# A state-space layer on one core: scaling C per head and adding the product across chunks onto the bank of the in-chunk product

## The chip, the cores and the metric

The kernel runs on one core of one Trainium2 chip. The metric is the device time of one execution in microseconds (us). Of the kernel before, three runs gave 3358.08, 3359.11 and 3360.46 us; the median is 3359.11 us.

## The reference

Input: 4 sequences of 512 tokens with 512 features, float32. After a layer norm, a projection gives for each token a gate and an x of 8192 features each (128 heads of 64), a B and a C of 8 groups with 128 features, and a step dt per head. B, C and x pass a causal convolution over 4 tokens and a silu. The state-space part, for head h with its group's B and C, cut into chunks (the reference uses 32 tokens, the kernel 128, which gives the same result), with `cum` the running sum of dt times A inside a chunk:

```
scores[i,j] = (C_i . B_j) * exp(cum_i - cum_j) * dt_j      for j <= i
y_intra_i   = sum_j scores[i,j] * x_j
y_inter_i   = (C_i * exp(cum_i)) . prev                     prev: state at the chunk's start
y           = y_intra + y_inter + D * x
```

The state at a chunk's end is the old one times exp(cum at the end), plus the sum of decayed outer products of B and x. Then y is multiplied by silu(gate), divided by the root mean square over each group's 1024 features, projected back to 512 features and normed; a router with 8 low-rank experts follows, and a second residual.

## The kernel before

**Tiling.** A unit is one group of heads of one sequence: 8 groups by 4 sequences, 32 units. A unit has 8 pairs, and a pair is two heads of 64 features, laid on the 128 partitions: head 0 on partitions 0 to 63, head 1 on 64 to 127. So there are 256 pairs.
**Stages and order.** Each engine runs its own list of instructions, written out by hand: a loop over slots k = 0 to 256 in each engine's block, with semaphores between them. In slot k TensorE does `project` x of pair k+2 (L587, 12 records of 512 columns), `within(k)` (L612), `turn(k+1)` (L598: x of the next pair is transposed into bank pW), in one slot of four a projection of the next unit's B or C (slots 3 and 4 of a unit's 8), in some slots small steps of the feed-forward part or of softplus, `output(k-1)` (L657, 12 records of 512 columns), `across(k)` (L623), at a unit's first slot `sum_squares` (L671), `project` the gate of pair k+2 (L587), and `carry(k+1)` (L636: the chunk states of the next pair into pW).

**Around the change.** `within` makes y_intra transposed, features on partitions, tokens in columns: per chunk and head one product, x of 64 features as weights, 128 tokens of scores S moving, into that head's half of bank pY. `across(k)` makes, per chunk but the first, one product with the state `prev` of both heads (128 columns) as weights and C moving, into bank pW. The decay comes after: on VectorE `inherit(k)` (L1193) multiplies pW by EC, which holds exp(cum), for head 0 on partitions 0 to 63 and for head 1 on 64 to 127, into `yi`; on GpSimd `sum_y` (L1565) adds `yi` to y. `skip` (L1183, VectorE) has made y from pY and D times x. Then `gate` (L1570, GpSimd), `hi` (L949, ScalarE), `lo` (L1574, GpSimd) and `output` in the next slot.

VectorE's order in a slot: `advance(k)` (L1145 copies the first chunk's state from pW, L1150 four steps; it releases `state_ok`), `scores(k+1)` (L1162, the masked scores times the decays, both in SBUF), `skip(k)`, `scale_x(k+1)` (L1175, xdt from pW), `convolve` x of pair k+2 (L1127, three steps), `inherit(k)`, then B or C convolutions, the feed-forward and softplus steps. GpSimd also makes xw (`weigh_x`, L1550) from xdt, for `carry`, and adds the squares (L1583).

`across` waits for `state_ok` and, since it writes pW, for xdt of the next pair. `carry` waits for `inherit` of the pair before, as it writes pW too. `turn(k+1)` waits for `state_ok` of pair k. `score` and `turn_b` use pY between pairs.

**Transfers.** All go by SP's queue: for pair q, EC is read from a scratch array in two transfers (`load_ec`, L441), each broadcast to the 64 partitions of a head, once `inherit` of the pair before is through. The other loads of the slot (weights, decays S) stand in the same list.

## Time and profile before

| what | value |
| --- | --- |
| median of three runs | 3359.11 us |
| the profiled execution, its own time | 3359.49 us |
| its span, first to last instruction | 3357.3 us |
| TensorE busy | 3281.5 us, 98% |
| VectorE busy | 2377.6 us, 71% |
| ScalarE busy | 2617.4 us, 78% |
| GpSimd busy | 1818.8 us, 54% |
| mean granted TensorE clock | 0.993 of full speed |

Busy is the time in which at least one instruction of that engine was running; TensorE's records overlap, so a group's mean duration times its count is more than its busy time. PE is TensorE, PEld its weight loads, DVE VectorE, ACT ScalarE, POOL GpSimd, SP the engine whose queue issues the transfers. L623 is line 623 of the kernel. A bracket at a row of a timeline gives the idle time ahead of it and what ended it.

### The profile page before, as it was taken

To read this page: it belongs to the slowest core of one execution; us is meant where nothing else is said; L and a number is where in the kernel's file an instruction comes from. 1 tells how busy PE (TensorE), PEld (TensorE's weight loads), DVE (VectorE), ACT (ScalarE), POOL (GpSimd) and SP (SyncE) were. 2 spreads that over 40 slices of the span, in tenths; PEclk is the share of its full clock that TensorE was granted. 3 is DMA by queue.
4 is the path that set the end of the run, shared out by engine and by line. 5 is a ranking of instruction groups with operands and counts; after the bars stand their busy time and mean duration, and the time that the engine had idled before them with its cause. 6 is when DMAs were issued, how large, how long until landed. Compare 5 with 4: busy or idle time off the path is not lost.

```text
span 3357.3 us, 58514 instructions
## 1 busy us (share of the span) xinstructions
PE 3281.5 (98%) x19408; PEld 2681.8 (80%) x19408; DVE 2377.6 (71%) x4138; ACT 2617.4 (78%) x5075; POOL 1818.8 (54%) x1613
## 2 busy tenths in 40 slices
PE   7999999999999999999999999999999999999996
PEld 5888888878878778888888878888788887788884
DVE  6767677777677766677677776777767777666665
ACT  7999999889777777777777767777877777777781
POOL 3777777776545545444445544455444455444453
PEclk9999999999999999999999999999999999999998
DMA  6777787767755555655665555566566565566660
GB/s 226 267 269 270 267 276 268 253 245 252 233 198 187 184 193 197 202 196 190 199 199 195 195 174 192 200 202 205 194 190 203 188 198 183 179 201 205 200 198 24
DMA packets 240168, 696.33 MB, mean 207 GB/s; under 512 B 29952, under 2 KB 67072, under 8 KB 239744
## 3 DMA queue, kind: packets, MB, share of 16 engines
q1 hardware_dynamic: 239872, 692.60, 61.7%
q8 instruction: 159, 2.61, 0.3%
q14 instruction: 137, 1.12, 0.1%
HBM read 577.13 MB, written 115.34 MB: 206 GB/s over the span
## 4 chain that ended last, share of the span: by engine, by line
PE 91%; DVE 6%; issue 1%; ACT 1%; DMA 0%; POOL 0%; DVEq 0%; POOLq 0%; SPq 0%; ACTq 0%
PE pA L587 44%; PE pO L657 21%; PE pY L612 7%; PE pW L623 5%; PE pW L636 5%; PE pW L598 4%; DVE conv L1127 1%; PE pA L758 1%; PE pY L681 1%; PE pW L671 1%; DVE prev L1150 0%; PE pO L758 0%; DVE wf L1371 0%; ACT S L910 0%; DVE raw L1340 0%
## 5 line engine op out<-in xcount | busy, mean ns | idle before, releaser
L587 PE MATMUL pA<-xT,Wc 128*128 128x512 f32 x6876 | 1726.5, 400 | 7.4 <-DVE xT L1240 3.8
L587 PEld LDWEIGHTS pA<-xT,Wc 128*128 128x128 f32 x6876 | 1251.3, 189 | 257.6 <-issue 5.4
L657 PE MATMUL pO<-Wo,gT 128*128 128x512 f32 x3072 | 778.6, 402 | 7.5 <-issue 6.1
L1127 DVE SCALAR_TENSOR_TENSOR conv<-pA,par,conv 128x511 f32<-128x511 f32 x954 | 711.7, 746 | 55.6 <-ACT conv L869 32.8
L657 PEld LDWEIGHTS pO<-Wo,gT 128*128 128x128 f32 x3072 | 567.4, 189 | 139.3 <-issue 20.7
L1565 POOL TENSOR_TENSOR y<-y,yi 128x384 f32<-128x384 f32 x256 | 266.4, 1041 | 719.1 <-DVE yi L1193 719.1
L910 ACT ACTIVATE S<-S,tok 128x128 f32<-128x128 f32 x2048 | 627.8, 389 | 8.3
L1550 POOL TENSOR_TENSOR xw<-xdt,tok 128x384 f32<-128x384 f32 x256 | 215.5, 842 | 476.2 <-DVE xdt L1175 476.1
L894 ACT ACTIVATE sgate<-pA 128x512 f32<-128x512 f32 x255 | 150.8, 591 | 403.8 <-POOL y L1570 403.4
L1162 DVE TENSOR_TENSOR S<-S,Gm 128x1024 f32<-128x1024 f32 x256 | 452.6, 1768 | 6.7 <-ACT S L917 6.7
L1574 POOL TENSOR_TENSOR gT<-y,gT 128x512 fp32r<-128x512 f32 x256 | 375.0, 1465 | 107.8 <-ACT gT L949 101.0
L1193 DVE TENSOR_TENSOR yi<-pW,EC 128x384 f32<-128x384 f32 x256 | 142.6, 557 | 352.8 <-PE pW L623 305.1
L1570 POOL TENSOR_TENSOR y<-y,sgate 128x512 f32<-128x512 f32 x256 | 332.6, 1299 | 37.0 <-POOL y L1565 0.4
L916 ACT ACT_TABLE_LOAD x256 | 328.4, 1283 | 4.6
L887 ACT ACT_TABLE_LOAD x256 | 328.4, 1283 | 4.6
L1583 POOL TENSOR_TENSOR ssq<-ssq,sq 128x512 f32<-128x512 f32 x222 | 317.7, 1431 | 2.1 <-ACT sq L961 2.1
L1183 DVE SCALAR_TENSOR_TENSOR y<-hsT,par,pY 128x512 f32<-128x512 f32 x256 | 190.8, 745 | 141.3 <-PE pY L612 140.5
L612 PEld LDWEIGHTS pY<-S,xdt 128*64 128x64 f32 x4096 | 218.3, 136 | 89.5 <-issue 65.5
L612 PE MATMUL pY<-S,xdt 128*64 128x128 f32 x4096 | 280.1, 279 | 0.0
L917 ACT ACTIVATE S<-S 128x1024 f32<-128x1024 f32 x256 | 267.3, 1044 | 0.0
L1145 DVE COPY prev<-pW 128x128 f32<-128x128 f32 x256 | 73.9, 289 | 265.8 <-PE pW L636 265.8
L1150 DVE SCALAR_TENSOR_TENSOR prev<-prev,cdec,pW 128x64 f32<-128x64 f32 x1024 | 242.1, 278 | 18.1
(185 smaller groups left out, 3617.9 us busy)
## 6 DMA issues: line engine op xcount, KB each, us to landing
Wc<-scratch_wc SPq DMA_DIRECT2D x432, 512.0 KB, 5.9
S<-scratch_cum SPq DMA_DIRECT2D x256, 512.0 KB, 4.5
Wo<-scratch_wo SPq DMA_DIRECT2D x192, 512.0 KB, 4.2
scratch_wc<-Wc SPq DMA_DIRECT2D x144, 512.0 KB, 4.4
EC<-scratch_ec SPq DMA_DIRECT2D x512, 96.0 KB, 2.9
scratch_wo<-Wo SPq DMA_DIRECT2D x64, 512.0 KB, 4.6
raw<-in_wc SPq DMA_DIRECT2D x73, 256.0 KB, 4.4
base<-in_wc SPq DMA_DIRECT2D x71, 256.0 KB, 4.2
```

Source lines behind the costliest of these rows:

```text
L587: mm = pe.matmul(bank_of[n][:, :], Wc[:, w % NW, wl, k, :], xT[:, (u // GROUPS) % 2, xl, k, :], start=(m == 0), stop=(m == 3 * KT - 1))
L612: mm = pe.matmul(pY[h * HD:(h + 1) * HD, c * P:(c + 1) * P], xdt[:, q % 2, c * P + h * HD:c * P + (h + 1) * HD], S[:, q % 3, h, c, :], sta ...
L657: mm = pe.matmul(pO[c][:, :], gT[:, gl, c * P:(c + 1) * P], Wo[:, q % NO, wl, :], start=(p == 0 and m == 0), stop=(p == XC - 1 and m == 2))
L887: act.activation(dst, conv[:, t % 2, :], ACT.Silu).then_inc(silued, 1)
L910: last = act.activation(S[:, q % 3, h, c, :], S[:, q % 3, h, c, :], ACT.Relu, bias=tok[:, b % 2, g, NEG, j:j + 1])
L916: act.activation(cdec[:, q % 4, :, :], cdec[:, q % 4, :, :], ACT.Exp, scale=-1.0).then_inc(cdec_ok, 1)
L917: act.activation(S[:, q % 3, :, :, :].rearrange("p h c i -> p (h c i)"), S[:, q % 3, :, :, :].rearrange("p h c i -> p (h c i)"), ACT.Exp, ...
L1127: ins = dve.scalar_tensor_tensor(out=conv[:, t % 2, s:], in0=bank_of[n][:, 0:SEQ - s], scalar=tap_of(kind, q, TAPS - 1 - s), in1=conv[:, t ...
L1162: dve.tensor_tensor(S[:, q % 3, :, :, :].rearrange("p h c i -> p h (c i)"), S[:, q % 3, :, :, :].rearrange("p h c i -> p h (c i)"), Gm[:, ...
L1570: pool.tensor_tensor(y[:, q % 2, :], y[:, q % 2, :], sgate[:, q % 2, :], ALU.mult).then_inc(g_ok, 1)
L1574: pool.tensor_tensor(gT[:, 1, :], y[:, q % 2, :], gT[:, 0, :].bitcast(F32), ALU.subtract).then_inc(g_lo, 1)
L1583: pool.tensor_tensor(ssq[:, :], ssq[:, :], sq[:, :], ALU.add).then_inc(ss_sum, 1)
```

## The change

`across(k)` now stands directly behind `within(k)`. It makes two products for each chunk but the first, one per head, each with the head's 64 columns of `prev` as weights and a C that has been multiplied by that head's decay, and adds them onto what `within` left in pY. EC now has, for each of two alternating buffers and each head, the decays on all 128 partitions; a new step `scale_c` on VectorE multiplies it in place by C. `inherit`, `sum_y` and the buffer `yi` are gone; `skip` waits for `across`.

```diff
-        EC = sb("EC", [P, (CH - 1) * P])
-        yi = sb("yi", [P, (CH - 1) * P])
+        EC = sb("EC", [P, 2, 2, (CH - 1) * P])
...
-                    if q > 0:
-                        sp.wait_ge(yi_ok, q)
+                    if q >= 2:
+                        sp.wait_ge(inter, q - 1)
                     for h in range(2):
                         row = q * 2 * CH + h * CH
-                        sp.dma_start(EC[h * HD:(h + 1) * HD, :],
-                                     dr["ec"][row + 1:row + CH, :].rearrange("h i -> (h i)").partition_broadcast(HD)
-                                     ).then_inc(ec_in, 16)
+                        sp.dma_start(EC[:, q % 2, h, :],
+                                     dr["ec"][row + 1:row + CH, :].rearrange("h i -> (h i)").partition_broadcast(P)
+                                     ).then_inc(ec_in[q % 2], 16)
...
                 load_ec(0)
+                load_ec(1)
...
-                    if is_pair(k + 1):
-                        load_ec(k + 1)
+                    if is_pair(k + 2):
+                        load_ec(k + 2)
...
-                                           S[:, q % 3, h, c, :], start=True, stop=True)
+                                           S[:, q % 3, h, c, :], start=(c == 0), stop=False)
...
                 def across(q):
+
+                    pe.wait_ge(ce_ok, q + 1)
                     pe.wait_ge(state_ok, q + 1)
-                    if is_pair(q + 1):
-                        pe.wait_ge(xdt_ok, q + 2)
-                    u = q // XC
                     for c in range(CH - 1):
-                        mm = pe.matmul(pW[:, c * P:(c + 1) * P], prev[:, c, :], CT[:, u % 2, (c + 1) * P:(c + 2) * P],
-                                       start=True, stop=True)
+                        for h in range(2):
+                            mm = pe.matmul(pY[h * HD:(h + 1) * HD, (c + 1) * P:(c + 2) * P],
+                                           prev[:, c, h * HD:(h + 1) * HD], EC[:, q % 2, h, c * P:(c + 1) * P],
+                                           start=False, stop=(c == CH - 2))
                     mm.then_inc(inter, 1)
 
                 def carry(q):
                     pe.wait_ge(xw_ok, q + 1)
-                    if q > 0:
-                        pe.wait_ge(yi_ok, q)
...
                 def sum_squares(u):
 
                     pe.wait_ge(ss_sum, (XC - 1) * (u + 1))
-                    if u == UNITS - 1:
-                        pe.wait_ge(yi_ok, NPAIR)
+                    if u < UNITS - 1:
+                        pe.wait_ge(xdt_ok, XC * (u + 1) + 2)
+                    else:
+                        pe.wait_ge(state_ok, NPAIR)
...
                     if is_pair(k):
                         within(k)
+                        across(k)
...
-                    if k >= NPAIR - 2 and is_pair(k):
-                        across(k)
...
-                    if k < NPAIR - 2:
-                        across(k)
...
-                            act.wait_ge(inter, XC * (q - 1))
+                            act.wait_ge(ce_ok, XC * (q - 1))
...
                 def skip(q):
-                    dve.wait_ge(intra, q + 1)
+                    dve.wait_ge(inter, q + 1)
...
-                def inherit(q):
-                    dve.wait_ge(inter, q + 1)
-                    if q > 0 and q % XC == 0:
-                        dve.wait_ge(ones_mm, q // XC)
-                    dve.wait_ge(ec_in, 32 * (q + 1))
-                    if q > 0:
-                        dve.wait_ge(y_sum, q)
-                    dve.tensor_tensor(yi[:, :], pW[:, 0:(CH - 1) * P], EC[:, :], ALU.mult).then_inc(yi_ok, 1)
+                def scale_c(q):
+
+                    u = q // XC
+                    dve.wait_ge(ec_in[q % 2], 32 * (q // 2 + 1))
+                    if q % XC == 0:
+                        dve.wait_ge(silued, conv_at["c", u] + 1)
+                    dve.tensor_tensor(EC[:, q % 2, :, :], EC[:, q % 2, :, :],
+                                      CT[:, u % 2, P:].unsqueeze(1).broadcast_to([P, 2, (CH - 1) * P]), ALU.mult
+                                      ).then_inc(ce_ok, 1)
...
                 mask_score(0)
+                scale_c(0)
                 scale_x(0)
...
                         convolve("x", k + 2)
-                    if is_pair(k):
-                        inherit(k)
+                    if is_pair(k + 1):
+                        scale_c(k + 1)
...
-                def sum_y(q):
-                    pool.wait_ge(y_ok, q + 1)
-                    pool.wait_ge(yi_ok, q + 1)
-                    pool.tensor_tensor(y[:, q % 2, P:], y[:, q % 2, P:], yi[:, :], ALU.add).then_inc(y_sum, 1)
-
                 def gate(q):
                     pool.wait_ge(gated, q + 1)
-                    pool.wait_ge(y_sum, q + 1)
+                    pool.wait_ge(y_ok, q + 1)
...
-                        sum_y(k)
                         gate(k)
```

## Rows read from the trace of the kernel before

**Rows 1.** The page: busy time, granted clock by slice, transfer queue.

```profile
PE 3281.5 (98%) x19408; PEld 2681.8 (80%) x19408; DVE 2377.6 (71%) x4138; ACT 2617.4 (78%) x5075; POOL 1818.8 (54%) x1613
...
PEclk9999999999999999999999999999999999999998
...
q1 hardware_dynamic: 239872, 692.60, 61.7%
```

**Rows 2.** Timeline, TensorE, one plain pair: start, us, engine, line, what.

```profile
1700.83 0.83 PE L636 MATMUL pW<-xw,Bt 128*128 128x128 f32 x6
1701.42 3.01 PE L587 MATMUL pA<-xT,Wc 128*128 128x512 f32 x12
1704.36 1.09 PE L612 MATMUL pY<-S,xdt 128*64 128x128 f32 x16
1705.38 0.66 PE L598 MATMUL pW<-ident,hsT 128*128 128x128 f32 x4
1705.79 3.02 PE L657 MATMUL pO<-Wo,gT 128*128 128x512 f32 x12
1708.65 0.83 PE L623 MATMUL pW<-CT,prev 128*128 128x128 f32 x6
1709.24 3.01 PE L587 MATMUL pA<-xT,Wc 128*128 128x512 f32 x12
1712.09 0.83 PE L636 MATMUL pW<-xw,Bt 128*128 128x128 f32 x6
```

**Rows 3.** Waits of TensorE: us in total, times, longest.

```profile
PE pW L598 <- DVE prev L1150: 16.4, 21, 3.4
PE pW L623 <- DVE xdt L1175: 9.1, 2, 6.4
...
PE pO L657 <- issue: 6.1, 11, 1.6
...
PE pW L636 <- DVE yi L1193: 3.3, 2, 1.7
```

**Rows 4.** Timeline, VectorE, the same plain pair and a projection slot.

```profile
1702.02 0.98 DVE L1150 SCALAR_TENSOR_TENSOR prev<-prev,cdec,pW 128x64 f32<-128x64 f32 x4
...
1705.50 0.75 DVE L1183 SCALAR_TENSOR_TENSOR y<-hsT,par,pY 128x512 f32<-128x512 f32 x1 [0.43 <-PE pY L612]
...
1709.52 0.56 DVE L1193 TENSOR_TENSOR yi<-pW,EC 128x384 f32<-128x384 f32 x1 [0.45 <-PE pW L623]
1712.95 0.29 DVE L1145 COPY prev<-pW 128x128 f32<-128x128 f32 x1 [2.88 <-PE pW L636]
...
1723.55 0.56 DVE L1193 TENSOR_TENSOR yi<-pW,EC 128x384 f32<-128x384 f32 x1 [3.23 <-PE pW L623]
```

**Rows 5.** Timeline, a slot after much other VectorE work: VectorE, then TensorE.

```profile
1157.64 0.29 DVE L1145 COPY prev<-pW 128x128 f32<-128x128 f32 x1
...
1159.10 0.63 PE L598 MATMUL pW<-ident,hsT 128*128 128x128 f32 x4 [0.93 <-DVE prev L1150]
```

**Rows 6.** Groups by line, TensorE's weight loads: count, busy us, mean ns, idle before.

```profile
L612 PEld LDWEIGHTS pY<-S,xdt 128*64 128x64 f32 x4096 | 218.3, 136 | 89.5 <-issue 65.5 <-DVE S L1162 23.6
```

**Rows 7.** VectorE's L1162 and L1193: duration ns least, median, most.

```profile
L1162 DVE TENSOR_TENSOR S<-S,Gm x256: 1215/2000/2365, 44.1 to 3282.1; 128x1024 f32<-128x1024 f32 x128
...
L1193 DVE TENSOR_TENSOR yi<-pW,EC x256: 547/558/559, 62.3 to 3293.8; 128x384 f32<-128x384 f32 x128
```

**Rows 8.** Timeline, TensorE, the tail.

```profile
3285.61 1.62 PE L623 MATMUL pW<-CT,prev 128*128 128x128 f32 x6 [2.68 <-DVE xdt L1175]
...
3290.58 0.83 PE L636 MATMUL pW<-xw,Bt 128*128 128x128 f32 x6
...
3299.83 1.87 PE L671 MATMUL pW<-ones,ssq 128*128 128x1 f32 x8 [3.30 <-DVE ssq L1395]
```

**Rows 9.** Transfers: count, KB each, median us to landing.

```profile
EC<-scratch_ec SPq DMA_DIRECT2D x512, 96.0 KB, 2.9
```

**Rows 10.** Waits of VectorE: us in total, times, longest.

```profile
DVE prev L1145 <- PE pW L636: 265.8, 140, 3.6
```

More of the change, by code:

```diff
@@ L127, in layer @@
         raw_in = sems(NRAW, "raw_in")
-        cum_in = sems(3, "cum_in")
+        cum_in, ec_in = sems(3, "cum_in"), sems(2, "ec_in")
         x_in, fx_in, f_out = sems(CH, "x_in"), sems(CH, "fx_in"), sems(CH, "f_out")
-        (par_in, wdt_in, bias_in, a_in, ffn_in, ec_in, cum_out, ec_out, consts, item, tapped, tap, conved, silued, gated, turned, xdt_ok,
-         xw_ok, states, carried, state_ok, cdec_ok, lagged, exped, s_ok, intra, inter, yi_ok, y_ok, y_sum, g_ok,
+        (par_in, wdt_in, bias_in, a_in, ffn_in, ce_ok, cum_out, ec_out, consts, item, tapped, tap, conved, silued, gated, turned, xdt_ok,
+         xw_ok, states, carried, state_ok, cdec_ok, lagged, exped, s_ok, intra, inter, y_ok, g_ok,
          g_hi, g_lo, squared, ss_sum, ones_mm, ss_ok, r_step, r_ok, o_mm, acc_ok, score_mm, gm_ok, bt_mm, bt_ok,
@@ L134, in layer @@
             sem(n) for n in (
-                "par_in wdt_in bias_in a_in ffn_in ec_in cum_out ec_out consts item tapped tap conved silued gated turned xdt_ok "
-                "xw_ok states carried state_ok cdec_ok lagged exped s_ok intra inter yi_ok y_ok y_sum g_ok "
+                "par_in wdt_in bias_in a_in ffn_in ce_ok cum_out ec_out consts item tapped tap conved silued gated turned xdt_ok "
+                "xw_ok states carried state_ok cdec_ok lagged exped s_ok intra inter y_ok g_ok "
                 "g_hi g_lo squared ss_sum ones_mm ss_ok r_step r_ok o_mm acc_ok score_mm gm_ok bt_mm bt_ok "
@@ L839, in _ @@
                 pe.wait_ge(ss_ok, UNITS)
-                pe.wait_ge(yi_ok, NPAIR)
                 route(LAST)
```

## The prediction

> **What bounds the kernel now.** I read the page first: the busy line, the clock line and the transfer queue [rows 1]. TensorE is busy 98% of the span at the high clock level (2.4 GHz) but for the first and last slice, VectorE 71%, GpSimd 54%, the transfer engines 62%. So an edit counts by what it does to TensorE's queue, and an edit on another engine counts only where it makes TensorE wait. Next comes TensorE's timeline over one plain pair [rows 2]: products stand shoulder to shoulder, and from one `carry` (L636) to the next it is 1712.09 - 1700.83 = 11.26 us. Then TensorE's waits [rows 3]: `turn` (L598) waits 16.4 us in 21 places for VectorE's state, `output` (L657) 6.1 us, `across` (L623) 9.1 us in two places, at the head and the tail, and `carry` 3.3 us. That small pool is all that better order can win; the longer product list is what it can lose. Last VectorE's timeline [rows 4, 5], to see how near it is to being late.
>
> The sum is made against the profiled execution: span 3357.3 us, its own time 3359.5 us, 0.4 us above the median of the three runs shown (3359.1).
>
> **Term 1, the product list.** Per pair the change takes away three products of 128 columns (6 records at L623) and adds six of 64 columns (12 records), which have the shape, the two partition halves and the length of those at L612. Removed: 1709.24 - 1708.65 = 0.59 us per pair [rows 2]. Added: L612 has 16 records per pair, and from its start to that of `turn` it is 1705.38 - 1704.36 = 1.02 us [rows 2]. Its weight loads are busy 218.3 us for 4096 records, 0.053 us each, 0.85 us per pair, and the remaining 0.17 us of each 1.02 is a gap before the next 128-column load [rows 6]. Since `across` now stands directly behind `within`, that gap is paid once as before, and the 12 records cost 12 x 0.053 = 0.64 us; with the start-up of the pitch I take 0.65. The low end is 0.64; the high end takes L612's whole 1.02/16 = 0.064 per record, 0.77. Value: 0.65 - 0.59 = +0.055 us (rounded down, since in the 31 places where `sum_squares` follows `across` the removed part is the full 128-column pitch), x 256 = **+14 us** (ends +10 and +46).
>
> The gap at L612 against `turn` is what the row shows. The Trainium skill, page "TensorEngine Tiling (Array Packing)", section Key Properties, says that changing the tiling mode drains the engine while different tiles load and multiply in parallel. By that rule the new place, behind another 64-column group, avoids a second drain; the trace agrees, with its 0.17 us at the one change back to 128 columns [rows 6].
>
> **Term 2, where `across` waits.** It needs the state (`advance`, L1150) and the scaled C. Before, `turn` stood there and waited for the same state, so the 16.4 us [rows 3] move and are not added to. In a plain pair the state is there at 1702.02 + 0.98 = 1703.00 and `turn` starts at 1705.38 [rows 2, 4], so `across`, which takes that place in the list, has about 2.4 us of room.
>
> VectorE's own list changes. `inherit` goes: 0.56 us per pair [rows 7]. `scale_c` comes: both operands in SBUF, 128x768. The nearest row is L1162, SBUF by SBUF of 128x1024: 1.215 us at the least, 2.0 median, 2.365 at the most [rows 7]. Scaled by 768/1024 that is 0.91, 1.5 and 1.8 us; since in the new order GpSimd will mostly be at `gate` or the sum of squares then, I take 1.5. So VectorE has +0.95 us per pair, 243 us in all: 2378 + 243 = 2621 us, 78% of the span, no bound by itself. Further, `skip` waits for `across` instead of `within`: 0.65 us later in pairs where it was waiting for TensorE (0.43 us of wait in the plain pair, [rows 4]). Against this goes the wait of `inherit` for `across`, which held VectorE: 0.45 us in a plain pair, 3.23 us where a B or C projection is in the slot [rows 4]. In a plain slot `advance` waited 2.88 us for `carry` [rows 4] and that pays all of it. In slots with a B or C projection VectorE gains 3.23 - 1.6 = 1.6 us; in slots with no such projection but with other VectorE work (the feed-forward or softplus steps) it loses up to 0.95 + 0.65 - 0.45 = 1.15 us. Rows 5 show such a place: `advance` begins without a wait at 1157.64, already late, and `turn` waits 0.93 us for it. Placing the work by the schedule, of the 21 waits about eleven follow a slot with a projection or a long `inherit` wait and lose some 7.5 us together, while seven or eight late places (three of each of two kinds, and the softplus step of the first sequence) gain 1.15 each, 8.3 us. Net **+1 us** (ends -14, all body waits gone, and +20, below).
>
> A rule of the skill speaks against this edit: "SBUF — State Buffer", section Who interferes with whom, has a VectorE instruction with two SBUF inputs and a GpSimd instruction that reads SBUF exclude each other for a whole instruction. L1162 agrees: its longest is 1.15 us above its shortest [rows 7]. By that rule `scale_c` could take 0.9 plus one whole GpSimd instruction, which is the first rival below.
>
> **Term 3, `output`.** It waits for the gated y's low half. Before, that chain began at `inherit` (1709.52, [rows 4]), ran through GpSimd's sum of y and the gate; now it begins at `skip`, some 3 us earlier even with the 0.65, and the GpSimd sum is gone. Besides, `output` now starts 0.65 us later within the slot. So the 6.1 us of [rows 3] go: **-6 us** (ends 0 and -6.1).
>
> **Term 4, head and tail.** At the head `across` of the first pair waited 6.4 us for xdt of the next, because it wrote the bank that `turn` had filled. It no longer does, but the gate projection behind it waits for ScalarE and `carry` for the same xdt, so most is lost again: **-1 us** (ends +2, -4). At the tail `across` waited 2.68 us at 3285.61 and `carry` of the last pair came at 3290.58 [rows 8]. In the new order `output` stands ahead of it and fills that wait: `carry` could come at about 3286.5. From there the last y, its square and the last column sum (L671 at 3299.83, which waited 3.30 us, [rows 8]) follow a chain shorter by GpSimd's sum. I take **-4 us** (ends 0, -5).
>
> **At nothing.** EC is transferred to 128 partitions for each head: 2 x 96 KB more per pair [rows 9], 50 MB over 696, so 61.7% becomes about 66%. It is issued once `across` is through, a pair and a half ahead of use; cover is that slot and a half (some 17 us against 2.9 us to landing). If it failed, `scale_c` would wait and then TensorE. SP holds back behind `across` instead of `inherit`, about 3 us earlier, so the loads of weights and decays queued behind it come earlier if anything. `carry` no longer waits for `inherit` (3.3 us, both in the first pairs, counted in the head). GpSimd loses 266 us of work, which hides nothing on TensorE.
>
> Sum: 14 + 1 - 6 - 1 - 4 = +4 us on 3359.5, or, against the median, 3363; as the high-side losses of term 2 and the low-side gains of term 3 are both rough, I say **3362 us**.
>
> **Rivals.**
> First, VectorE becomes late (slower). 116 of 256 `advance` steps began without a wait for `carry` (L1145 waited in 140 of its 256 places, [rows 10]); the point from which it decides is the 2.4 us of room above. If `scale_c` takes 1.8 us and a third of those 116 tip over by 0.4 us, it is 39 x 0.4 = 16 us: 3378. For it: [rows 5]. Against: the 2.88 us that most plain pairs have [rows 4].
> Second, the 64-column products do not keep their pitch behind `within`, since they wait for two signals and a fresh weight: one more gap of 0.17 us per pair [rows 6] is 0.17 x 256 = 43 us: 3405. In the extreme, the halves do not overlap and a record costs the 128-column 0.098: 12 x 0.098 - 0.65 = 0.53, 135 us more, 3497.
> Third, faster: the body waits of [rows 3] all vanish (VectorE is freed from waiting for `across`, GpSimd from the sum): 14 - 14 - 6 - 3 - 4 = -13, so 3346 at best, 3349 with some left. For it: long `inherit` waits, 3.23 us. Against: term 2's slots without a projection.
> Fourth, it does not do what it says: scaled C arrives by the transfer queue too late or the freed GpSimd time has nobody waiting for it. The latter is nearly true already; with term 3 and 4 at zero it gives 3359.5 + 15 = 3374.
>
> **How the numbers follow.** A measurement of this kernel can tell 0.2%, 6.7 us: below 3352.4 is faster, above 3365.8 slower. The forecast 0.48 (its own range 3354 to 3372, so 0.38 within and 0.10 slower), VectorE late 0.15, lost pitch 0.10, faster 0.20, fourth 0.07 (0.04 slower, 0.03 within). Faster 0.20, same 0.41, slower 0.39. The range 3347 to 3382 leaves out the lost pitch and the tails, 0.15 to 0.2.
>
> **What would show it.** Term 1: the new product group takes 0.65 us from its start to `turn`'s; 0.8 or a gap ahead of it means the second rival. Term 2: `scale_c` near 1.5 us, waits for the state on the new line of 14 to 18 us, longer after slots without a projection. Term 3: `output` no longer waits. Term 4: the last column sum comes 3 to 4 us earlier relative to the last `within`. I am wrong in kind if VectorE's lateness shows in plain pairs, or if TensorE's plain pair is not 11.3 us.

## The result, and the profile after

The changed kernel takes 3330.25 us (median of 6 runs, 3327.03 to 3332.32) against 3359.31 us of the kernel before (6 runs beside them): ratio 0.9914, 95% interval [0.9904, 0.9923]. It is 0.86% faster. The forecast was 3362 us with a range from 3347 to 3382, so the prediction was wrong: the time lies below the whole range, and below the third rival too (3349). The profiled execution of the kernel after took 3327.03 us, the shortest of its six: the spans read below differ by 32.0 us, the medians by 29.1.

The page of the kernel after, busy time by engine and the transfer queue, to be read beside [rows 1]:

```profile
span 3325.2 us, 60658 instructions
...
PE 3272.6 (98%) x20944; PEld 2670.3 (80%) x20944; DVE 2386.0 (72%) x4138; ACT 2621.4 (79%) x5075; POOL 1541.8 (46%) x1357
...
q1 hardware_dynamic: 272640, 742.93, 65.3%
```

The span fell by 32.0 us, from 3357.3 to 3325.2. TensorE is as full as before and has 1536 records more, but its busy time is 8.9 us shorter. VectorE has 2386 us and not the 2621 of Term 2. GpSimd has 277 us less, most of it `sum_y`.

TensorE's timeline over a plain pair of the kernel after, to be read beside [rows 2]:

```profile
1689.09 1.09 PE L612 MATMUL pY<-S,xdt 128*64 128x128 f32 x16
1690.01 0.82 PE L623 MATMUL pY<-EC,prev 128*64 128x128 f32 x12
1690.77 0.66 PE L598 MATMUL pW<-ident,hsT 128*128 128x128 f32 x4
...
1694.05 2.88 PE L587 MATMUL pA<-xT,Wc 128*128 128x512 f32 x12
1696.77 0.83 PE L635 MATMUL pW<-xw,Bt 128*128 128x128 f32 x6
...
1700.29 1.09 PE L612 MATMUL pY<-S,xdt 128*64 128x128 f32 x16
```

From one L612 to the next it is 11.20 us (11.207 at the median of 56 such slots); before it was 11.25. `within` and `across` together take 1690.77 - 1689.09 = 1.68 us, 0.655 more than `within` alone took. Not foreseen was this: the gate projection (L587 at 1694.05) takes 1696.77 - 1694.05 = 2.72 us up to `carry`, and before it took 2.85 [rows 2]. The product across chunks stood ahead of that projection; with it, 0.13 us of the projection's time went too.

TensorE's waits after (us in total, times, longest), beside [rows 3]:

```profile
PE pY L623 <- DVE prev L1147: 5.5, 8, 2.3
...
PE pA L587 <- DVE conv L1124: 4.6, 11, 0.9
...
PE pO L656 <- issue: 1.2, 2, 0.8
```

The wait for the state, now at `across`, is 5.5 us in 8 places; at `turn` it was 16.4 in 21. `output` waits 1.2 us where it waited 6.1. The wait of projections for the convolution that empties their bank grew from 3.1 us in 4 places to 4.6 us in 11. One further wait, 5.5 us at the head, is new: the first slot's gate projection waits for the low half of its weights (L1539, GpSimd).

VectorE's new instruction (least, median and most in ns; the first and last start):

```profile
L1189 DVE TENSOR_TENSOR EC<-EC,CT x256: 942/950/2082, 40.5 to 3260.8; 128x768 f32<-128x768 f32 x128
```

`scale_c` takes 0.95 us at the median, near the low end of Term 2's bounds (0.91), not its 1.5.

Where the 32.0 us went, from TensorE's timelines of both kernels, slot by slot (a slot runs from one `within` to the next):

| stretch | us |
|---|---|
| up to slot 2 | -1.9 |
| 187 slots of the body that changed by between -0.3 and +0.1 us | -4.3 |
| 33 slots that became more than 0.1 us longer | +6.9 |
| 32 slots that became more than 0.3 us shorter | -24.8 |
| slot 254 | -3.9 |
| from the last `within` to the end | -4.1 |

So the gain is in 32 slots. The largest part of it is the time that TensorE stood ahead of `turn` for the state: in those 32 slots the time from L612's start to the next group was 14.1 us over the 1.025 of a plain pair, and after it is 0.5 us over 0.924. Another 9.7 us is the time from `turn`'s start to `output`'s; 5.6 us of it is recorded as idle time ahead of `output`, which waits for the gated y. The last 1.5 us is the shorter pair.

One such place, as the kernel before has it. First VectorE in the slot ahead (a projection slot), then GpSimd, then the wait of TensorE that follows:

```profile
1538.13 0.56 DVE L1193 TENSOR_TENSOR yi<-pW,EC 128x384 f32<-128x384 f32 x1 [2.44 <-PE pW L623]
...
1540.83 1.00 DVE L1284 TENSOR_TENSOR acc<-acc 128x512 f32<-128x512 f32 x1
1541.87 1.67 DVE L1286 SCALAR_TENSOR_TENSOR acc<-z,acc 128x512 f32<-128x512 f32 x1
1543.57 1.66 DVE L1291 TENSOR_TENSOR acc<-acc,a_b 128x512 f32<-128x512 f32 x1
```

```profile
1538.84 1.02 POOL L1565 TENSOR_TENSOR y<-y,yi 128x384 f32<-128x384 f32 x1 [4.44 <-DVE yi L1193]
...
1541.24 1.74 POOL L1583 TENSOR_TENSOR ssq<-ssq,sq 128x512 f32<-128x512 f32 x1
1542.95 1.73 POOL L1574 TENSOR_TENSOR gT<-y,gT 128x512 fp32r<-128x512 f32 x1
```

```profile
1546.93 0.63 PE L598 MATMUL pW<-ident,hsT 128*128 128x128 f32 x4 [1.60 <-DVE prev L1150]
```

The same place after, VectorE and then GpSimd:

```profile
1525.69 0.68 DVE L1282 TENSOR_TENSOR acc<-acc 128x512 f32<-128x512 f32 x1
1526.40 0.69 DVE L1284 SCALAR_TENSOR_TENSOR acc<-z,acc 128x512 f32<-128x512 f32 x1
1527.13 0.69 DVE L1289 TENSOR_TENSOR acc<-acc,a_b 128x512 f32<-128x512 f32 x1
```

```profile
1520.74 1.29 POOL L1564 TENSOR_TENSOR y<-y,sgate 128x512 f32<-128x512 f32 x1
1524.01 1.29 POOL L1577 TENSOR_TENSOR ssq<-ssq,sq 128x512 f32<-128x512 f32 x1 [1.99 <-ACT sq L958]
1528.61 1.30 POOL L1568 TENSOR_TENSOR gT<-y,gT 128x512 fp32r<-128x512 f32 x1 [3.30 <-ACT gT L946]
```

Before, y was whole only after `inherit`, so GpSimd ran four operations in a row, from 1538.84 to 1544.68, beside three softplus steps of VectorE (they use the tile `acc` as scratch; 4.33 us together), and both engines are slow there: 1.67 and 1.66 us on VectorE, 1.74 and 1.73 us on GpSimd. The ends of the rows show how: 1541.83 (L1284), 1542.98 (L1583), 1543.54 (L1286), 1544.68 (L1574), 1545.23 (L1291). Each GpSimd instruction ends 1.14 to 1.15 us after one of VectorE, and each of VectorE 0.55 to 0.56 us after one of GpSimd, as if the two took turns by whole instructions. After, y is whole after `skip`, GpSimd's work is spread over the slot, the same three steps take 2.06 us, and the wait of 1.60 us is gone. Two things differ between the pictures: VectorE no longer stands 2.44 us at `inherit`, and GpSimd's work falls elsewhere and is less. The experiments take them apart.

### The profile page after: what moved, and what is told of

It reads as the page before. It is cut to its first block, busy times and chain, and to the rows that moved or that the text cites. A ratio compares the mean times of both kernels' runs of the same rounds, so it can differ in the third digit from the quotient of the medians.

```text
span 3325.2 us, 60658 instructions
## 1 busy us (share of the span) xinstructions
PE 3272.6 (98%) x20944; PEld 2670.3 (80%) x20944; DVE 2386.0 (72%) x4138; ACT 2621.4 (79%) x5075; POOL 1541.8 (46%) x1357
## 3 DMA queue, kind: packets, MB, share of 16 engines
q1 hardware_dynamic: 272640, 742.93, 65.3%
## 4 chain that ended last, share of the span: by engine, by line
PE 92%; DVE 4%; ACT 2%; issue 1%; DMA 0%; POOL 0%; SPq 0%; DVEq 0%; POOLq 0%; ACTq 0%
PE pA L587 45%; PE pO L656 20%; PE pY L612 7%; PE pW L635 5%; PE pY L623 5%; PE pW L598 4%; DVE conv L1124 2%; PE pA L759 1%; PE pY L682 1%; PE pW L672 1%; ACT S L907 1%; PE pO L759 0%; DVE S L1159 0%; PE pY L690 0%; DVE xdt L1172 0%
## 5 line engine op out<-in xcount | busy, mean ns | idle before, releaser
L587 PE MATMUL pA<-xT,Wc 128*128 128x512 f32 x6876 | 1708.0, 397 | 13.5 <-POOL Wc L1539 5.5
L587 PEld LDWEIGHTS pA<-xT,Wc 128*128 128x128 f32 x6876 | 1265.5, 189 | 289.3 <-issue 24.4
L1568 POOL TENSOR_TENSOR gT<-y,gT 128x512 fp32r<-128x512 f32 x256 | 345.6, 1350 | 503.3 <-ACT gT L946 503.0
L1159 DVE TENSOR_TENSOR S<-S,Gm 128x1024 f32<-128x1024 f32 x256 | 426.8, 1667 | 6.3 <-ACT S L914 6.3
L1564 POOL TENSOR_TENSOR y<-y,sgate 128x512 f32<-128x512 f32 x256 | 339.5, 1326 | 0.6 <-DVE y L1180 0.6
L612 PEld LDWEIGHTS pY<-S,xdt 128*64 128x64 f32 x4096 | 218.3, 136 | 89.5 <-issue 75.7
L612 PE MATMUL pY<-S,xdt 128*64 128x128 f32 x4096 | 280.1, 279 | 0.0
L866 ACT ACTIVATE conv<-pA,par 128x512 f32<-128x512 f32 x318 | 242.2, 762 | 21.8 <-PE pA L587 21.8
L884 ACT ACTIVATE hsT<-conv 128x512 f32<-128x512 f32 x256 | 162.0, 633 | 115.1 <-DVE conv L1124 112.7
```

Of the source, the lines that this page charges most:

```text
L587: mm = pe.matmul(bank_of[n][:, :], Wc[:, w % NW, wl, k, :], xT[:, (u // GROUPS) % 2, xl, k, :], start=(m == 0), stop=(m == 3 * KT - 1))
L612: mm = pe.matmul(pY[h * HD:(h + 1) * HD, c * P:(c + 1) * P], xdt[:, q % 2, c * P + h * HD:c * P + (h + 1) * HD], S[:, q % 3, h, c, :], sta ...
L884: act.activation(dst, conv[:, t % 2, :], ACT.Silu).then_inc(silued, 1)
L1159: dve.tensor_tensor(S[:, q % 3, :, :, :].rearrange("p h c i -> p h (c i)"), S[:, q % 3, :, :, :].rearrange("p h c i -> p h (c i)"), Gm[:, ...
L1564: pool.tensor_tensor(y[:, q % 2, :], y[:, q % 2, :], sgate[:, q % 2, :], ALU.mult).then_inc(g_ok, 1)
L1568: pool.tensor_tensor(gT[:, 1, :], y[:, q % 2, :], gT[:, 0, :].bitcast(F32), ALU.subtract).then_inc(g_lo, 1)
```

## The experiments

Line numbers are each kernel's own. Ratios are to the kernel before.

**The place of the product across chunks.** Theory: half the point of the change is where the 64-column products stand. a1_place is the kernel after with `across` at its old place between `output` and the gate projection (but for the last two pairs), and with `skip` behind the convolution.

```
- within(k); across(k); turn(...); output(k - 1)
+ within(k); turn(...); output(k - 1); across(k)      # skip(k) behind convolve("x", k + 2)
```

> The kernel after, with the product across chunks moved back to its old place, behind `output` and ahead of the gate projection (the last two pairs excepted), and `skip` set behind the convolution so that VectorE is not held by it. Place theory: what paid was the place, since a group of float32 products between two groups of fp32r products makes the group behind it slower (2.85 against 2.72 us for the gate projection) and a 64-column group between 128-column groups pays a changeover of its own. A plain pair is then 1.02 + 0.41 + 2.86 + about 0.9 + 2.85 + 0.59 + 2.94 = 11.57 us instead of 11.21, and the time is up by 254 x 0.36 = 91 us, to 3421 (ratio to before 1.018). Relief theory (the freed GpSimd and VectorE paid, the place is worth nothing): at most the changeover of 0.17, a pair of 11.3 to 11.4 us, 3350 to 3375 us (ratio 0.998 to 1.005).

Measured: 3450.0 us, ratio 1.0278 [1.0261, 1.0295], above the 3421 of the place theory and far from the relief theory. TensorE's timeline:

```profile
1753.22 3.02 PE L656 MATMUL pO<-Wo,gT 128*128 128x512 f32 x12
1756.17 0.88 PE L623 MATMUL pY<-EC,prev 128*64 128x128 f32 x12
1756.98 3.03 PE L587 MATMUL pA<-xT,Wc 128*128 128x512 f32 x12
1759.85 0.83 PE L635 MATMUL pW<-xw,Bt 128*128 128x128 f32 x6
```

`output` takes 2.95 us to the next start (2.87 after), the product 0.81 (0.756 after) and the projection 2.87 (2.72 after); the plain pair is 11.59 us. The 62 slots with a B or C projection are about 1 us longer, with 27.0 us of waits of a projection for the convolution. That `skip`, which now stands right ahead of `scale_c` and the B or C convolution, delays it is argued; this part, some 40 us, is no price of the product's place. b1_halves is the kernel before with its product across chunks cut into 64-column halves, at its place:

```
- mm = pe.matmul(pW[:, c*P:(c+1)*P], prev[:, c, :], CT[...], ...)
+ for h in range(2):
+     mm = pe.matmul(pW[h*HD:(h+1)*HD, c*P:(c+1)*P], prev[:, c, h*HD:(h+1)*HD], CT[...], ...)
```

> The kernel before, with one part of the change alone: the product across chunks in 64-column halves (12 records for 6), still into pW and still in its old place. Place theory: the halves pay for a changeover at both ends there, some 0.9 us where the wide ones took 0.59, so 254 x 0.3 = +78 us, 3437 (ratio 1.023). Rival (halves cost only their records, 0.0546 us each, in whatever place): 12 x 0.0546 - 0.585 = +0.07 us, +18 us, 3377 (ratio 1.005).

Measured: 3432.39 us, 1.0218 [1.02, 1.0235], as the place theory had it (3437). The plain pair is 11.59 us here too, 0.33 over before. So halves between 128-column groups cost 0.33 us a pair (b1 as a whole lost 73.5 us), and the change pays that nowhere, since its halves stand behind `within`.

**What the removed group had cost.** The plain pair says 0.585 + 0.128 us. To see whether a float32 group lengthens the projection behind it, a2_tap32 adds one float32 product between `output` and the gate projection in 190 slots of the kernel after; a3_tap32r adds the same product in the fast float32 mode. Nobody reads it.

```
+ pe.matmul(pW[:, SS:SS+P], ident[:, :], mask[:, :], start=True, stop=True)                # a2
+ pe.matmul(pW[:, SS:SS+P], xT[:, b, 0, 0, 0:P], xT[:, b, 0, 1, 0:P], start=True, ...)     # a3
```

> The kernel after, with one more float32 product of 128 by 128 by 128 (two records) between `output` and the gate projection in 190 slots; its result is not used. Place theory: two records at the 0.11 us pitch, 0.22 us, and 0.13 us more in the projection behind, which goes from 2.72 to 2.85: 190 x 0.35 = +66 us, 3396 (ratio 1.011). Rival (the kind of the neighbour is worth nothing, the short projection of 2.72 comes from elsewhere, such as its operands arriving earlier): the projection stays at 2.72, 190 x 0.22 = +42 us, 3372.

> The same as a2_tap32, but the extra product is in the fp32r form of its neighbours, one record of 128 columns; its result is not used. Place theory: no change of kind, so the projection stays at 2.72 and only the record's own time comes on top, some 0.06 to 0.11 us: 190 x 0.09 = +17 us, 3347 (ratio 0.996). Rival (any group that comes between costs the changeover, of whatever kind): projection at 2.85, +0.2 us each, +40 us, 3370.

Measured: a2 3367.6 us, 1.0029 [1.0017, 1.004]; a3 3346.15 us, 0.9962 [0.9948, 0.9976]. TensorE's timeline of a2, then of a3:

```profile
1713.01 0.38 PE L829 MATMUL pW<-mask,ident 128*128 128x128 f32 x2
1713.15 3.02 PE L587 MATMUL pA<-xT,Wc 128*128 128x512 f32 x12
1716.00 0.83 PE L635 MATMUL pW<-xw,Bt 128*128 128x128 f32 x6
```

```profile
1717.41 0.23 PE L829 MATMUL pW<-xT 128*128 128x128 f32 x1
1717.47 2.96 PE L587 MATMUL pA<-xT,Wc 128*128 128x512 f32 x12
1720.27 0.83 PE L635 MATMUL pW<-xw,Bt 128*128 128x128 f32 x6
```

From start to start the float32 product takes 0.14 us and the projection 2.85 instead of 2.72 us: +0.13, the sum that the change won. The fast product takes 0.06 and the projection 2.80: +0.08. Neither expectation was met as it stood. a2 took 37 us more than after, not 66 or 42; a3's 16 us is the place theory's 17, but its projection did not stay at 2.72.

The single records say where the 0.13 lies. Behind the product across chunks the first record of the projection starts only 31 ns after that product's last one, where its other records stand 111 apart, and then takes 314 ns to the next, where behind `output` it takes 227. Together that is 345 ns, against 112 + 227 = 339. So two thirds of the 0.13 is the removed group's own last record, which a reading from start to start puts down to the projection. Only some 0.045 us is the projection being slower: its other records stand 231 ns apart and not 227. a2 agrees: two records at 112 ns are 0.22 us, and the plain pair grew by 0.27.

Over all 190 slots the two products cost 39.5 and 18.7 us, less than 190 times their plain pair's 0.27 and 0.14. In slots with a small step between `turn` and `output` they cost less or nothing: in 12 of them `output` and a3's product take 2.875 + 0.113 = 2.99 us up to the projection, and in the kernel after `output` alone takes 2.99. There something outside TensorE's list holds the projection's start.

**The same, in the other direction.** If one float32 group less between two fast groups is worth 0.13 us more than its own records, `sum_squares` can give it as well: behind it the projection takes 2.86 us, and its first record takes 323 ns to the next although the record ahead of it has its full 112. c6_squares moves its 8 products behind the gate projection, next to `carry`, in 31 slots, with the mean and the root later to match.

```
- output(k-1); sum_squares(u-1); project(gate); carry(...)
+ output(k-1); project(gate); sum_squares(u-1); carry(...)
```

> The kernel after, with the TensorE products of the squares' sum (float32) moved from between two fast-mode groups to behind the gate projection, next to the carried states' float32 products, and the mean and the root taken later to match. Theory (a float32 group between two fast-mode groups makes the projection behind it 0.137 us longer, as the added group did): where it moves, one changeover less, some 31 slots by 0.137 us = 4.2 us less, 3326 us against 3330. Rival: the squares' chain ends later and the accumulation and the output behind it wait, then no gain or up to 6 us more, 3330 to 3336.

Measured: 3355.05 us, 0.9989 [0.998, 0.9998]: slower than after by some 25 us. TensorE's timeline, and its largest wait:

```profile
962.51 2.89 PE L587 MATMUL pA<-xT,Wc 128*128 128x512 f32 x12
965.24 0.95 PE L672 MATMUL pW<-ones,ssq 128*128 128x1 f32 x8
966.53 0.91 PE L635 MATMUL pW<-xw,Bt 128*128 128x128 f32 x6 [0.35 <-DVE ss L1197]
```

```profile
PE pW L635 <- DVE ss L1197: 12.1, 31, 1.7
```

The projection did become 2.73 us instead of 2.86, as the theory has it. But the sum of squares and `carry` share a bank, and `carry` now waits until VectorE has read the sum: +0.49 and +0.08 us, a slot of +0.39, 31 times. The rest of the loss, some 13 us, is 3.5 us in one slot, nearly 1 us in nine others and up to 0.65 in a few more; TensorE's waits for the convolution rose from 4.6 to 11.3 us. Whether the later mean's steps on VectorE make it late was not followed up. The rival had the direction, and its 0 to 6 us were too few; the term is confirmed as a term, and can't be had this way.

**GpSimd's addition or VectorE's order.** b4_nosum is the kernel before without GpSimd's addition (y lacks the part across chunks). a4_pooladd is the kernel after with such an addition put in. b6_memset has the addition of before replaced by a fill of 128x1024 with a constant into a spare tile, which reads nothing and takes 0.95 us (here too y lacks the part across chunks).

```
- pool.tensor_tensor(y[:, q%2, P:], y[:, q%2, P:], yi[:, :], ALU.add)                     # b4: left out
+ pool.tensor_tensor(yi[:, :], y[:, q%2, P:], y[:, q%2, P:], ALU.add)                     # a4: ahead of gate
- pool.tensor_tensor(y[...], y[...], yi[:, :], ALU.add)
+ pool.memset(spare[:, :], 0.0)                                                            # b6
```

> The kernel before without GpSimd's addition of yi to y, so that the part of y across chunks is left out; `gate` still waits for `inherit`. Relief theory: -8 to -15 us, 3344 to 3351 (ratio 0.996 to 0.998). Order theory: -1 to -4 us, one addition less in the chains of head and tail, 3355 to 3358 (ratio 0.999).

> The kernel after, with an addition of 128x384 on GpSimd ahead of `gate`, of the size and in the place of the one that the change removed; its result is not used. Relief theory (that the waits of TensorE for VectorE fell from 16.4 to 5.5 us and those of `output` from 6.1 to 2.1 because GpSimd has 266 us less to do and holds up fewer VectorE instructions): +8 to +15 us, 3338 to 3345 (ratio 0.994 to 0.996), and the waits for L1147's state return to over 12 us. Order theory (the waits fell since VectorE no longer stands at `inherit` until `across` is through, and since the gate starts from `skip`): at most +1 to +3 us, most of it one addition more in the chain at the tail, 3331 to 3333.

> The kernel before with GpSimd's addition of yi to y replaced by a memset of 128x1024 of a buffer of its own, in the same place and of about the same length, so that the part of y across chunks is left out and GpSimd reads no SBUF there. b4_nosum, which had nothing in that place, was 20.7 us faster than before. Sharing theory (the addition cost time because it held up VectorE's instructions that read two SBUF operands, and small ones too): most of that stays, 3340 to 3345 (ratio 0.994 to 0.996), and VectorE's busy time is near the 2341 us of b4_nosum. Chain theory (it cost time because it stood in GpSimd's list ahead of `gate` and `lo`, whose result `output` waits for): back to 3354 to 3359 (ratio 0.999 to 1.000), with VectorE's busy time near 2341 all the same.

Measured: b4 3338.89 us, 0.9937 [0.992, 0.9954]; a4 3335.02, 0.9926 [0.991, 0.9943]; b6 3351.04, 0.9974 [0.9963, 0.9986]. None of the three met a forecast: b4 gained 20.7 us, more than the relief theory's 8 to 15; a4 cost 4.8 us over after, between the order theory's 3 and the relief theory's 8; b6 gained 8.2 us, between its two theories.

b7_inherit is the kernel before with `inherit` behind the B/C convolution in the 62 projection slots, so that VectorE does not stand at it.

```
- if is_pair(k): inherit(k)
+ if is_pair(k) and not extra_of(k): inherit(k)      # else behind the B/C convolution
```

> The kernel before, with `inherit` (the addition of the product across chunks, on VectorE) moved behind the B/C convolution in the 62 slots that have that projection. Theory 1 (order: VectorE standing at `inherit` for the product across makes the later work of the slot late): the waits of `carry`'s change of place that follow those slots go, 5 to 8 us less, 3352 to 3354 us. Theory 2 (only GpSimd's addition beside VectorE makes it late): the time stays within 2 us of the kernel before, 3357 to 3361. If `inherit` is itself late for the output, the time rises over 3361.

Measured: 3407.63 us, 1.0144 [1.0129, 1.016]: the third case of its expectation. VectorE in the slot shown above:

```profile
1568.42 2.32 DVE L1127 SCALAR_TENSOR_TENSOR conv<-pA,par,conv 128x511 f32<-128x511 f32 x3 [2.08 <-ACT conv L869]
...
1571.83 1.38 DVE L1286 SCALAR_TENSOR_TENSOR acc<-z,acc 128x512 f32<-128x512 f32 x1
1573.25 1.67 DVE L1291 TENSOR_TENSOR acc<-acc,a_b 128x512 f32<-128x512 f32 x1
1574.84 1.50 DVE L1297 TENSOR_SCALAR tok<-acc 128x512 f32<-128x512 f32 x1
```

```profile
PE pO L657 <- issue: 25.7, 30, 2.0
PE pW L598 <- DVE prev L1150: 18.7, 16, 3.3
PE pW L636 <- DVE yi L1193: 15.6, 18, 1.7
```

The stand of 2.44 us at `inherit` became one of 2.08 us at the convolution, for ScalarE; GpSimd still falls on the softplus steps (1.38, 1.67 and 1.50 us); TensorE still waits for the state behind this slot, 1.68 us. And `carry` and `output` now wait for `inherit`. In five other of the 32 slots a wait of 0.34 to 0.45 us for the state did go, in three it grew by 0.9 us, and the sum stayed. So the stand at `inherit` by itself was not what had to go.

What the five kernels show together, in the 32 slots of the gain (time ahead of the next group over that of a plain pair, and the slots' whole time against before):

| kernel | time ahead of the next group, us | slots against before, us |
|---|---|---|
| before | 14.1 | 0 |
| before, `inherit` later (b7) | 15.0 | +11.7 |
| before, fill in place of the addition (b6) | 11.3 | -6.2 |
| before, no addition (b4) | 2.6 | -19.7 |
| after, addition put in (a4) | 1.4 | -22.1 |
| after | 0.5 | -24.8 |

In these slots the addition costs some 20 us in the old order and 3 in the new. A fill that reads nothing, in its place, keeps 13.5 of the 20. So it is not chiefly the addition's own clash with VectorE: it pushes the gate, the square sum and the gated y behind it onto VectorE's late steps. That holds for the sum, and not in every slot: in three of them the wait of 1.0 us fell to 0.2 with the fill. VectorE's busy time lies in the middle, 2377.6 us before, 2357.8 with the fill, 2340.8 without either. These rows are b6's VectorE in the same slot, with GpSimd's three operations starting at 1535.73:

```profile
1537.60 1.67 DVE L1287 SCALAR_TENSOR_TENSOR acc<-z,acc 128x512 f32<-128x512 f32 x1
1539.30 1.66 DVE L1292 TENSOR_TENSOR acc<-acc,a_b 128x512 f32<-128x512 f32 x1
```

Either remedy alone, no addition or y whole at `skip`, wins most of it; the two overlap and their gains don't add. The Trainium skill, page "SBUF — State Buffer", section Who interferes with whom, has a VectorE instruction with two SBUF inputs collide with a GpSimd instruction that reads SBUF, and not with one that only writes. The trace agrees in that these steps take 0.69 us alone and 1.67 us beside GpSimd's reading operations; whether the fill itself costs them nothing no row here shows, since it ran beside the convolution.

In a4 `scale_c` shows the same clash:

```profile
L1191 DVE TENSOR_TENSOR EC<-EC,CT x256: 942/1817/1984, 39.1 to 3264.3; 128x768 f32<-128x768 f32 x128
```

It has 1.82 us at the median, for 0.95 after, and VectorE is busy 2531.9 us. TensorE's wait for the state is 7.2 us in 10 places and not 5.5 in 8. So even a `scale_c` beyond my 1.5 us would have cost TensorE under 2 us in waits for the state: the first rival's mechanism exists, and its price is small in this order (a4 as a whole is 4.8 us slower than after).

**The place of `scale_c`.** In c1_early it stands ahead of `skip`; c3_loadec adds to that the load of the decays right behind the load of cumulated sums; c4_loadonly has that load alone; c5_all is c3 with `skip` behind the convolution.

```
- skip(k); ...; convolve("x", k+2); scale_c(k+1)
+ scale_c(k+1); skip(k); ...; convolve("x", k+2)      # c1;  c5: skip(k) last
- load_cum(k+3); ... weights ...; load_ec(k+2)
+ load_cum(k+3); load_ec(k+2); ... weights ...        # c3, c4, c5
```

> The kernel after, with `scale_c` on VectorE ahead of `skip`, where VectorE waits 1.55 us for `across` in a plain pair, instead of behind the convolution. GpSimd makes the low half of y (L1568) at about that time, so `scale_c` may meet it and take up to 2 us instead of 0.95. Theory that VectorE's lateness is the last loss in the body: the waits for its state (5.5 us), the 1.0 us at the gate projection in three slots and those of the convolution (4.6 us) shrink, -5 to -8 us, 3322 to 3325 (ratio 0.990). Rival (the meeting with GpSimd makes `scale_c` outlast the wait, so that `skip`, xdt and the convolution come later and the projections behind them wait for their bank): +3 to +10 us, 3333 to 3340.

> c1_early (`scale_c` ahead of `skip`) with the load of EC moved in SP's list to directly behind the load of the decays, ahead of the stores and loads of weights. In c1_early VectorE waited 63.8 us in 34 places for EC to land, and the time was 17 us above the kernel after. Transfer theory (that loss was the late EC alone): the waits for EC go to near 0, and the time is 3322 to 3330 (ratio 0.989 to 0.992), level with or a little below the kernel after. Rival (it is `scale_c` ahead of `skip` that costs, since it meets GpSimd and makes the convolution late): still 3340 or more.

> The kernel after with only the load of EC moved ahead of the stores and loads of weights. It tells what the load's move does by itself. EC has a slot and a half to land there (VectorE waited for it once, 2.0 us), so both theories say no change, 3328 to 3333 (ratio 0.991); if the earlier EC pushes out weights that TensorE needs (its one wait for the low half of weights, 5.5 us, is in the first pairs), +2 to +5 us.

> c3_loadec with `skip` moved behind the convolution as well. In slots with one small product of the feed-forward or softplus steps the gate projection waits about 0.13 us for a bank that the convolution frees, and the convolution stands behind `skip`, which waits for `across`. Bank theory: these waits go (some 40 slots of 0.13 to 0.17 us, and 4.6 us of waits for L1124), 5 to 8 us below c3_loadec, 3316 to 3325 (ratio 0.988 to 0.990). Rival (the later `skip` makes gate, `hi` and `lo` late for `output`): 2 to 8 us above c3_loadec.

Measured: c1 3347.45 us, 0.9963 [0.9949, 0.9977]; c3 3344.44, 0.9958 [0.9941, 0.9974]; c4 3331.17, 0.9917 [0.99, 0.9933]; c5 3342.05, 0.9948 [0.9931, 0.9965]. VectorE's wait in c1, and TensorE's in c3:

```profile
DVE EC L1189 <- DMA EC<-scratch_ec: 63.8, 34, 5.3
```

```profile
PE pA L587 <- DVE conv L1124: 14.5, 20, 2.6
```

c1 waits for the transfer, but c3, where that wait is gone (2.5 us left), is only 3 us better and 14 above after: the rival's side. Some 10 of the 14 us are TensorE's waits for the convolution, 14.5 us where after has 4.6: it stands 1 us later in VectorE's list, and the next projection needs its bank. c5, expected 5 to 8 us below c3 or 2 to 8 above, is 2.4 below with intervals that overlap, so the later `skip` decides nothing. The transfers had cover to spare at the place the change gave them (c4, as expected: no difference).

**The tail.** b5_tail is the kernel before with `output` ahead of `across` for the last pair but one; it ran once, so it has no interval.

```
- if k >= NPAIR - 2 and is_pair(k): across(k)
+ if k >= NPAIR - 1 and is_pair(k): across(k)
```

> The kernel before, with the last pair but one in the regular order: `output` of the pair before it stands ahead of its `across`. If the tail's gain of the change comes from the wait of `across` for xdt (2.68 us) being filled by `output`, then the last `carry` comes some 2.5 to 4 us earlier and the span is 2.5 to 4 us shorter, about 3354. Rival (the tail's gain is the shorter chain from the last `skip`, without yi and its sum, and the wait is worth nothing): span within 1 us of 3357.3.

Measured: span 3355.9 us, 1.4 shorter than before where 2.5 to 4 were expected. Slot 254 is 2.8 us shorter and the rest of the tail 0.3 longer; the other 1.1 us lie in slots that the edit does not touch. So 2.8 of slot 254's 3.9 is `output` filling the wait. The tail after, TensorE's timeline, beside [rows 8]:

```profile
3263.34 1.09 PE L612 MATMUL pY<-S,xdt 128*64 128x128 f32 x16
...
3271.92 1.05 PE L672 MATMUL pW<-ones,ssq 128*128 128x1 f32 x8 [2.67 <-DVE ssq L1393]
```

From the last `within` to the last column sum it is 3271.92 - 3263.34 = 8.6 us, as long as before (8.5). The other 4.1 us are won behind it. The kernels over the 28 us from that sum on (start and end, us, busy time of PE, PEld, DVE, ACT and POOL with counts, granted clock, DMA share, GB/s), before, then after, then c4_loadonly:

```profile
3299.83:3328.00 28.17, 18.01 (x53) 12.85 (x54) 19.21 (x62) 2.68 (x4) 9.35 (x18) 0.59 0.00 0
```

```profile
3271.92:3300.00 28.08, 16.88 (x69) 11.79 (x70) 20.43 (x73) 3.65 (x7) 9.34 (x18) 0.76 0.00 0
```

```profile
3273.50:3301.50 28.00, 17.46 (x56) 12.11 (x56) 19.13 (x62) 3.09 (x5) 9.34 (x18) 0.63 0.00 0
```

The granted clock was 0.76 of the high level after and 0.59 before, so more of that stretch ran at 2.4 GHz and less at 1.2; it held 69 records for 53. c4_loadonly has the same lists as after on every engine but for one load's place, and behind its last column sum it took 56.3 us at 0.63, where after took 53.3 and before 57.4. So at least 3 of the 4.1 us came with the clock of that one profiled execution and not with the change. That is about the 3.2 us by which it is shorter than the median.

## Why the prediction was wrong

**The failed steps.** Terms 1 and 2 of the sum: +14 and +1 us forecast, about -4 (beside +6.9 in 33 slots) and -14 measured in the body.

**Term 1, the product list: mis-sized.** The added part was right as a sum, 0.65 forecast and 0.655 measured. Its split was not: the new group takes 0.756 us from its start to `turn`'s, where the sign named was 0.65 (and 0.8 would have spoken for the second rival), and `within` became 0.101 shorter than in [rows 2], as its gap is 0.10 and not the 0.17 taken from weight loads [rows 6]. The removed part was taken as 0.59 us, from the start of L623 to the start of the next group. It was 0.585 + 0.128: the reading from start to start leaves out some 0.08 us of the last record, which the prediction counted only for the 31 places with `sum_squares`, and the projection behind it was 0.045 us slower. Each plain pair became 0.047 us shorter, not 0.055 longer. The sum could have been read from the trace of before, where a fast group of twelve takes 2.85 us behind `across` [rows 2] and 1722.69 - 1719.89 = 2.80 us behind another fast one; TensorE's timeline of the projection slot behind those of [rows 2]:

```profile
1719.89 2.96 PE L657 MATMUL pO<-Wo,gT 128*128 128x512 f32 x12
1722.69 0.83 PE L623 MATMUL pW<-CT,prev 128*128 128x128 f32 x6
```

What a group costs hangs on what stands ahead of it. Not foreseen at all were 33 slots, 32 of them with a small step or a projection between `turn` and `output`, now 0.14 to 0.5 us longer: `across` used to stand ahead of the gate projection and gave its bank the time to be emptied. TensorE's recorded waits for the convolution rose only from 3.1 to 4.6 us. a3 shows that something outside TensorE's list holds the projection there; that it is the convolution is argued, not shown. Two slips of the sum change nothing: the low end of this term is +13 and not +10 (0.05 x 256), and the clock line of [rows 1] has only the last slice below its top digit.

**Term 2, the waits: wrong sign.** `scale_c` took 0.95 us, not 1.5, because GpSimd was idle beside it; but a4 shows that even 1.82 us would have cost under 2 us in all of the state's waits. What failed is the sentence on gains and losses by slot: it weighed VectorE's list by its own durations, and gave "GpSimd loses 266 us of work, which hides nothing on TensorE" as an edit at nothing. That was the costliest sentence: GpSimd's work was on TensorE's path only through `output`, but its operations lengthened VectorE's late steps, 0.69 to 1.67 us each, and these were on it through the state. VectorE's busy time rose by only 8 us where `scale_c` less `inherit` is 105: its other instructions became 97 us shorter. b4 shows the same in the old order, where the edit costed at nothing is worth 20.7 us of 3359.6.

**Term 3, `output`: right in kind, too small.** Forecast -6 (ends 0 and -6.1). Its recorded waits fell from 6.1 to 1.2 us, but the time from `turn`'s start to `output`'s in the 32 slots fell by 9.7. The recorded waits were no upper end.

**Term 4: head right, tail half.** Head -1 forecast, -1.9 measured. The head's gate projection did wait, 5.5 us, but for GpSimd's low half of the weights and not for ScalarE. Tail -4: slot 254 gave -3.9 by the mechanism named (b5: 2.8 of it). The last column sum did not come earlier relative to the last `within`, against my sign for it; the further 4.1 us came for the most part with the granted clock of the profiled execution.

**At nothing, the transfers: right.** The queue is busy 65.3% (66 forecast), VectorE waited once for the decays, 2.0 us, and c4's earlier load changes nothing.

**The rivals.** The third, faster, named the mechanism, "VectorE is freed from waiting for `across`, GpSimd from the sum", and lost by its size: it could give back only the recorded waits, and had +14 us of Term 1 in it. With Term 1 at -4 its own sum would be 3359.5 - 4 - 14 - 6 - 3 - 4 = 3328.5, within 2 us of the measured time. That closeness is luck: it leaves out the 6.9 us of the longer slots, and its 6 us for `output` are 3.7 too few. Its chance of 0.20 was too low. The second rival's mechanism is real, 0.33 us a pair (b1, a1), but only between 128-column groups; behind `within` it does not arise, as forecast. The collision of VectorE's two-input steps with GpSimd, which I set against the change, spoke for it: 1.67 us became 0.69 where it mattered.

Open are the 33 longer slots' exact cause, why the granted clock in the tail differs from execution to execution, and how the overlap of the two remedies (GpSimd's list shorter, y whole earlier) divides where both would do.

## To carry to other kernels

Cost a removed product group by the distance between its neighbours' normal positions, the group behind it included, since part of its last record can be booked on the first record behind it. Do not write an engine off because TensorE never waits for it: look up what its operations lie beside, and compare the shortest and longest durations of the same instruction on the engine that TensorE does wait for. Before an engine's list is rearranged to end one stand, name the wait that comes next (for b7 the convolution, 2.08 us for 2.44; for c6 the shared bank, 12.1 us). Compare a profiled execution with the median of its kernel before its stretches are put down to a change: here 3 of the 32 us were its own.

## What the runs showed of the hardware

- A fast float32 projection of 12 records took 2.72 us behind another fast group of 12, 2.80 behind one short fast product, 2.85 behind float32 products; behind those, its first record starts 31 ns after their last and takes 314 ns.
- A group of 64-column halves between 128-column groups cost 0.33 us a pair more (b1), spread over `output` (2.86 to 2.95), itself (0.59 to 0.81) and the projection behind it (2.85 to 2.87); behind another 64-column group its 12 records took 0.756 us, the change back to 128 columns included.
- The same VectorE steps took 0.68 to 0.69 us alone and up to 1.67 us beside GpSimd, whose own operations went from 1.29 to 1.74 us; their ends alternate, 1.15 and 0.55 us apart. `scale_c` took 0.95 us against 1.82.
- One list of TensorE's work behind the last column sum took 53.3 us at a granted clock of 0.76 over its first 28 us (after) and 56.3 at 0.63 (c4).
